# Opening of a cross-attention and expert layer: x in four transfers, weights asked for by ScalarE, mask sums and second q moved

**Trace summary.** How to read it: one execution, slowest core, us unless ns; L and a number is a source line. 1 busy time by engine, 2 the same in 40 slices (tenths; PEclk the granted TensorE clock), 3 DMA queues, 4 the chain that set the end, 5 groups by cost and what they waited for, 6 DMA issues and landing times.

```text
span 771.7 us, 14927 instructions
## 1 busy us (share of the span) xinstructions
PE 718.1 (93%) x5258; PEld 570.7 (74%) x5258; DVE 605.6 (78%) x1439; ACT 487.9 (63%) x821; POOL 236.3 (31%) x232
## 2 busy tenths in 40 slices
PE   7789999999999999898799998999999999999992
PEld 4445665656565656565678778999999999999992
DVE  6877897789779787973678965988888888888750
ACT  1678888778886888784313104666776766667651
POOL 6437606260253700002211010133333333333313
PEclk9999999999999999999889999999999999999997
DMA  7594455241460311002500016677777777767522
GB/s 258 159 243 130 106 148 128 74 119 35 139 160 26 107 42 42 16 14 83 190 1 29 27 42 205 217 207 214 205 208 209 199 209 203 213 194 197 158 42 28
DMA packets 78365, 100.82 MB, mean 131 GB/s; under 512 B 5728, under 2 KB 55264, under 8 KB 78304
## 3 DMA queue, kind: packets, MB, share of 16 engines
q1 hardware_dynamic: 72160, 91.65, 39.4%
q0 software_dynamic: 6144, 8.39, 6.1%
HBM read 82.20 MB, written 17.83 MB: 130 GB/s over the span
## 4 chain that ended last, share of the span: by engine, by line
PE 72%; DVE 11%; issue 6%; DMA 4%; POOL 2%; ACT 1%; SPq 1%; DVEq 0%; POOLq 0%; ACTq 0%
PE ps_t L1210 9%; PE ps_t L1288 7%; PE ps_u L1221 7%; PE ps_t L1289 7%; PE ps_t L1290 7%; PE ps_s L1200 5%; PE ps_s L1402 4%; PE ps_s L1404 4%; PE ps_s L1403 4%; PE ps_u L1288 2%; PE ps_u L1289 2%; PE ps_u L1290 2%; DMA ctx_sb<-in_ctxT 2%; PE ps_m L1243 2%; DVE pt L905 2%
## 5 line engine op out<-in xcount | busy, mean ns | idle before, releaser
L743 ACT ACTIVATE sp<-sp,mn 128x512 f32<-128x512 f32 x256 | 180.8, 720 | 56.5 <-DVE mn L897 55.2
L897 DVE CUSTOM_DVE_ANT_0 sp<-ps_s,am 128x512 f32<-128x512 f32 x256 | 171.9, 686 | 55.8 <-PE ps_s L1200 55.0
L1210 PEld LDWEIGHTS ps_t<-ident,sp 128*128 128x128 f32 x1024 | 123.7, 141 | 53.6 <-issue 25.6
L1210 PE MATMUL ps_t<-ident,sp 128*128 128x128 f32 x1024 | 155.5, 274 | 7.5 <-DVE pt L905 3.8
L1288 PE MATMUL ps_t<-x_hi,w_hi 128*128 128x256 f32 x384 | 110.6, 288 | 2.6 <-DVE x_lo L1136 2.6
L1289 PE MATMUL ps_t<-x_lo,w_hi 128*128 128x256 f32 x384 | 108.0, 281 | 0.0
L1290 PE MATMUL ps_t<-x_hi,w_lo 128*128 128x256 f32 x384 | 107.8, 281 | 0.0
L714 POOL DMA_INDIRECT xg<-xn_rows,idx x32 | 37.9, 1186 | 209.7 <-DVE wt L1131 204.9
L1200 PE MATMUL ps_s<-ks,qs 96*128 96x512 bf16 x256 | 97.3, 382 | 3.2 <-DMA ks<-k_parts 3.1
L750 ACT ACTIVATE pt<-ps_t 128x512 f32<-128x512 f32 x160 | 93.5, 584 | 9.1 <-PE ps_u L1221 8.6
L864 ACT ACTIVATE gl<-ps_t 128x256 f32<-128x256 f32 x96 | 36.8, 384 | 70.5 <-PE ps_t L1290 69.7
(11 more groups left out here) (214 smaller groups left out, 1458.0 us busy)
## 6 DMA issues: line engine op xcount, KB each, us to landing
raw<-in_WgT SPq DMA_DIRECT2D x32, 512.0 KB, 4.2
raw<-in_WuT SPq DMA_DIRECT2D x32, 512.0 KB, 3.8
wd<-in_WdT SPq DMA_DIRECT2D x32, 512.0 KB, 4.4
q_stacks<-parts SPq DMA_DIRECT2D x48, 128.0 KB
qs<-q_stacks SPq DMA_DIRECT2D x15, 384.0 KB, 4.4
mk<-in_mask SPq DMA_DIRECT2D x14, 256.0 KB, 6.2
k_parts<-parts SPq DMA_DIRECT2D x24, 128.0 KB
am<-in_adj SPq DMA_DIRECT2D x3, 1024.0 KB, 7.4
```

What stands on the lines that cost most here:

```text
L743: act.activation(sp[u % SP_RING][:, :], sp[u % SP_RING][:, :], ACT.Exp, bias=mn[:, u % SP_RING:u % SP_RING + 1], scale=-1.0).then_inc(s_ex ...
L897: dve.tensor_tensor_reduce(sp[u % SP_RING][:, :], ps_s[u % 3][:, :], am[b % 2][:, qt, :], 1.0, LARGEST, ALU.add, ALU.min, mn[:, u % SP_RIN ...
L1210: i = pe.transpose(ps_t[s % 3][:, P * qt:P * qt + P], sp[(4 * h + qt) % SP_RING][:, P * kt:P * kt + P], ident[:, :])
```

**Timings so far.**

- median of 3 runs: 776.36 us (772.66 to 777.68)
- profiled execution: its time, its span: 773.44 us, 771.7 us
- PE / DVE / ACT / POOL busy: 718.1 / 605.6 / 487.9 / 236.3 us
- first score matmul starts: 21.04 us
- PE busy in 0 to 21 us, 21 to 26 us, 26 to 40 us: 14.96, 3.94, 10.43 us
- PE busy in 56 to 80 us: 23.67 of 24.00 us

**Computes.**

```python
def heads(x, W, bias):                       # 16 heads of 16
    y = jnp.einsum('bse,ef->bsf', x, W.T) + bias
    return y.reshape(b, s, H, D).transpose(0, 2, 1, 3)
Q = heads(layernorm(x), Wq, bq); K = heads(ctx, Wk, bk); V = heads(ctx, Wv, bv)
scores = jnp.einsum('bhqd,bhkd->bhqk', Q, K) / sqrt(D) + adj
scores = jnp.where(mask == 0, -inf, scores)
weights = softmax(scores)
x = x + einsum('bhqk,bhkd->bhqd', weights, V) @ Wo.T + bo
...                                          # experts and shared expert
```

**Patch.** The first x comes in four transfers of one tile each, with a semaphore each; its statistics wait for each tile. A new semaphore counts the normed tiles of the first batch, and TensorE transposes tile by tile as they come, into both banks; q's first half of the contraction waits only for the first transposed half. ScalarE's queue asks for k's weights, the first context and q's weights, ahead of its program. The mask sums that VectorE makes move from steps -11 and -6 to -9 and 3. The second q moves from step -8 to 2, the second k from 2 to 4, and the first v from 5 to 6.

```diff
-         (-10, "sk", 0, "act", 3), (-9, "sk", 1, "act", 4), (-8, "q", 1, "dve", 0), (-7, "sq", 0, "act", 5),
-         (-6, "sq", 1, "act", 6)]
-START_LATER = [(2, "k", 1, "dve"), (5, "v", 0, "dve"), (8, "v", 1, "dve"), (11, "v", 2, "dve"), (14, "v", 3, "dve")]
+         (-10, "sk", 0, "act", 3), (-9, "sk", 1, "act", 4), (-7, "sq", 0, "act", 5), (-6, "sq", 1, "act", 6)]
+START_LATER = [(2, "q", 1, "dve"), (4, "k", 1, "dve"), (6, "v", 0, "dve"), (8, "v", 1, "dve"), (11, "v", 2, "dve"), (14, "v", 3, "dve")]
...
-            load_x(0)
-            sp.dma_start(wk[:, :, :], WkT.rearrange("(c p) f -> p c f", p=P)).then_inc(s_wk, 16)
-            load_ctx(0)
+            for t in range(QT):
+                sp.dma_start(x1[:, t, :], x_v[:, t, :]).then_inc(s_x0[t], 16)
...
-            sp.dma_start(wq[:, :, :], WqT.rearrange("(c p) f -> p c f", p=P)).then_inc(s_w, 16)
...
         def _(act):
+            act.dma_start(wk[:, :, :], WkT.rearrange("(c p) f -> p c f", p=P)).then_inc(s_wk, 16)
+            act.dma_start(ctx_sb[:, :, :], ctxT.rearrange("(c p) t -> p c t", p=P)[:, :, 0:S]).then_inc(s_cin, 16)
+            act.dma_start(wq[:, :, :], WqT.rearrange("(c p) f -> p c f", p=P)).then_inc(s_w, 16)
...
-                if t == QT - 1:
+                if n == 0:
+                    i.then_inc(s_xn0, 1)
+                elif t == QT - 1:
                     i.then_inc(s_xn, 1)
...
-                if s in (-11, -6):
-                    first_am(2 if s == -11 else 3)
+                if s == -9:
+                    first_am(2)
+                if s == 3:
+                    first_am(3)
...
-                            if which == 1:
+                            if which == 1 and b == 0:
+                                dve.wait_ge(s_x0[t], 16)
+                            elif which == 1:
                                 dve.wait_ge(s_x[b], 16)
...
+                if j.kind == "xT" and b == 0:
+                    if i:
+                        return
+                    for t in range(QT):
+                        pe.wait_ge(s_xn0, t + 1)
+                        for c in range(DC):
+                            last = pe.transpose(bank(job["xT", 0, c])[:, P * t:P * t + P], xn[:, t, P * c:P * c + P], ident[:, :])
+                            if t == QT - 1 and c < DC - 1:
+                                last.then_inc(s_m, 1)
...
+                            if j.kind == "q" and b == 0 and i == 0:
+                                wait_job(pe, "xT", 0, c)
                             last = pe.matmul(m[:, :], w[:, c, P * i:P * i + P], src[:, c, :], start=(c == 0), stop=(c == DC - 1))
```

More of the change, by code:

```diff
@@ L361, in build @@
         s_x = [sem(f"x_in{b}") for b in range(B)]
+        s_x0 = [sem(f"first_x_in{t}") for t in range(QT)]
+        s_xn0 = sem("first_tiles_normed")
         s_cin = sem("ctx_in")
@@ L450, in load_ctx @@
             def load_ctx(b):
-                if b:
-                    wait_job(sp, "v", b - 1, 3)
+                wait_job(sp, "v", b - 1, 3)
                 sp.dma_start(ctx_sb[:, :, :], ctxT.rearrange("(c p) t -> p c t", p=P)[:, :, S * b:S * b + S]).then_inc(s_cin, 16)
@@ L539, in _ @@
                 if b >= 0 and s % BATCH_STEPS == (31 if b == B - 1 else 44):
-                    sp.wait_ge(s_xn, norm_n[2, b] + 1)
+                    sp.wait_ge(s_xn, norm_n[2, b])
                     sp.dma_start(xn2_d.rearrange("(n p) d -> p n d", p=P)[:, QT * b:QT * b + QT, :], xn[:, :, :]).then_inc(s_xst, 16)
@@ L639, in add_bias @@
                     pool.wait_ge(s_ws, 16 * 3)
-                pool.wait_ge(s_xn, norm_n[1, b] + 1)
+                pool.wait_ge(*((s_xn, norm_n[1, b]) if b else (s_xn0, QT)))
                 for t in range(QT * b, QT * b + QT):
@@ L907, in statistics @@
             def statistics(n, b, t):
-                if n:
-                    dve.wait_ge(s_xn, n)
+                if n == 1:
+                    dve.wait_ge(s_xn0, QT)
+                elif n:
+                    dve.wait_ge(s_xn, n - 1)
                 dve.bn_stats(stats[:, t, :], x1[:, QT * b + t, :]).then_inc(s_bn, 1)
@@ L1228, in fill @@
                     pe.wait_ge(s_done[j.before.engine], j.before.done)
-                if j.kind in ("xT", "xn2T"):
-                    pe.wait_ge(s_xn, norm_n[1 if j.kind == "xT" else 2, b] + 1)
+                if j.kind == "xT" and b == 0:
[7 more added lines that the diff above has]
+                                last.then_inc(s_m, 1)
+                elif j.kind in ("xT", "xn2T"):
+                    pe.wait_ge(s_xn, norm_n[1 if j.kind == "xT" else 2, b])
                     for t in range(QT):
@@ L1233, in fill @@
                 if j.kind in "qk":
-                    if j.kind == "q":
+                    if j.kind == "q" and b:
                         wait_job(pe, "xT", b, 1)
```

**After the run.** Change in run time: +0.51%.

The changed kernel is slower: 777.88 us (median of 20 runs) against 773.81 us for the kernel before (median of 20), a ratio of 1.0051, 95% interval 1.0036 to 1.0066. That is 3.9 us (773.81 x 0.0051). The profiled execution took 779.18 us, its span is 777.4 us. The 776.36 us of the table before are the median of three runs; the twenty give 773.81 us.

The account below looks back on a forecast made before the run. The prediction took a chain of transfers and VectorE as the bound where the change acts. It summed 2.5 - 0.3 = 2.2 us gained, 776.36 - 2.2 = 774.2 us, and predicted 774.0 us, between 769.5 and 778.0 us.

Parts of the forecast that it names:

- The landing of x and context: Opening transfers: context lands later, 0.3 us allowed; x lands later too, but statistics by tile end before k's matmuls, costing nothing.
- The third mask sum: Between k's split and q's emptying: its removal takes 2.66 us off the chain, of which about 2.5 us is gained.
- q's fill ending near 13.4 us: Before q's emptying: q's fill begins about half of 1.09 us sooner, ending beside VectorE's end with k at 13.27 us.
- The work moved among the first scores: First scores: mask sums and second q cost VectorE about 0.8 + 0.7 us each, mostly covered by TensorE's 3.06 us wait.
- Kept to the end: From the opening to the kernel's end: the 2.2 us gain stays because TensorE's work follows behind that chain.
- The prediction's rival, slower: Opening: context lands 3 to 4 us later than 8.21 us, delaying every store; about 778 us, no chance of its own.

**Why the prediction was wrong.**

**The cause.** Forecast were 774.0 us and a gain of 2.2 us on the 776.36 us of three runs; beside the 773.81 us of twenty the kernel lost 3.9 us (ratio 1.0051, 1.0036 to 1.0066). The main cause is the second queue: k's weights, the first context and q's weights, asked for by ScalarE at the same time as x, made x's last tile land at 7.98 us, where all of x had been there by 4.66 us. With these three transfers alone put back behind x on SyncE's queue the ratio was 0.9992 (0.9970 to 1.0015), and the first score matmul started at 18.99 us instead of 23.38 us (21.04 us before the change). The move of the second q and of a mask sum among the first scores is a second cause: with these alone put back the ratio was 1.0012 (0.9993 to 1.0031). The two do not add up, and their times' intervals overlap; at the second batch's k projection, where the changed kernel is 4.45 us behind, putting back the queue takes away 3.09 us (60.47 - 57.38) and putting back the places 1.92 us (60.47 - 58.55).

**The landing of x and context.** The prediction allowed 0.3 us for the first context landing later, and held that statistics and k's matmuls hide x: "both end before k's matmuls do: nothing on the path". This is the step that failed first, and it failed in its sign: context landed sooner (k's fill, which waits for it, started at 6.68 instead of 8.26 us), and x became the path. No run shows the 0.3 us: with the one queue and the rest of the change k's fill started at 7.28 us, and with nothing left of the change but x in four transfers and the work by tile at 7.47 us; why context lands sooner there stays open. The norm of the last tile ended at 14.02 us (11.33 + 2.69), 5.4 us behind the end of k's fill (6.68 + 1.93), where it had ended at 10.04 us, beside it. The prediction said that x lands later, but not by how much: 0.5 MB of x stood on one queue and 1.05 MB on the other, and of the 1.63 MB that had moved by 7.98 us 1.57 MB were these. The Trainium skill says, in "DMA: Bandwidth & Descriptors", section "Issuing engines are not separate DMA queues", that transfers started by different engines run on the same 16 DMA engines and interleave, so that a second issuing engine saves only the asking. The trace agrees that they share: the asking of the four transfers of x was over at 2.61 us, and the last landed at 7.98 us with the second queue and by 5.02 us without it. What the second queue saved in asking for the context was 0.56 us (1.27 instead of 1.83 us).

**The third mask sum.** The prediction took it out of the chain ahead of q's emptying, for 1.13 + 0.84 + 0.69 = 2.66 us. It did leave the chain, but the term was mis-sized. The 1.13 us were read as waiting, and VectorE as done with k at 13.27 us; it was done at 14.47 us. The 1.13 us were the rest of VectorE's own last subtraction of k's split, which lasted 1.63 us while GpSimd made a mask sum, against 0.69 us for the same operation on q's parts with GpSimd idle. The timeline of the kernel before:

```profile
12.61 1.31 POOL L634 TENSOR_TENSOR am<-mk,am 128x512 f32<-128x512 f32 x1
12.84 1.63 DVE L985 TENSOR_TENSOR parts<-q,parts 128x512 bf16<-128x512 f32 x1
```

and of the changed kernel, where it came back:

```profile
15.96 1.49 POOL L632 TENSOR_TENSOR am<-mk,am 128x512 f32<-128x512 f32 x1
16.37 1.63 DVE L991 TENSOR_TENSOR parts<-q,parts 128x512 bf16<-128x512 f32 x1
```

What the move itself takes off the chain is the sum's own 1.53 us. The half of this step that rests on q's fill ending near 13.4 us holds only without the second queue: there it ended at 12.96 us, and in the changed kernel at 18.97 us. Without the second queue q's emptying started at 13.41 instead of 15.86 us, but only 1.47 us of these 2.45 us came from the mask sum; 0.77 us came from k's split no longer running beside GpSimd's mask sum, and 0.21 us from its starting sooner. GpSimd's mask sum then fell on the split of q, whose first subtraction took 1.63 us instead of 0.69 us. So it is luck that the 2.05 us gained there at the first score lie close to the 2.2 us that were forecast.

**The work moved among the first scores.** The prediction let the 3.06 us that TensorE stood waiting for `ks` (k's stacks, loaded back from DRAM for the ninth score) cover the second q and the mask sum there: "I take back nothing". Failed. From the first score to the ninth it took 9.27 us before, the wait included, and 12.26 us after, with no wait for `ks` left. The work was counted by engine, but it is a chain: mask sum, fourth score's mask add, emptying of q, then the second k in the same PSUM bank, then the fifth score, with TensorE standing 2.32 us. With filler matmuls that kept the clock at 1.00 the stretch took 10.57 us: so about 1.30 us is what the chain cost beyond the covered wait, and 1.69 us went with the clock. Without the second queue the stretch took 13.56 us, at a granted clock that fell to 0.58 in 18 to 21 us, and the 2.05 us gained at the first score were gone by the ninth.

**The clock was not in the sum.** After TensorE stood waiting 3.19 us for the normed x, its granted clock went from 1.00 to 0.50 (12 to 18 us), and after it stood 2.32 us for the second k to 0.60 in 30 to 33 us; q's fill took 3.64 us at the lower level. With filler matmuls in these waits the clock stayed at 1.00, the fill took 1.96 us, and the ninth score came 2.71 us sooner, half of the 5.33 us lost there. The time of that kernel, 1.0024 (0.9996 to 1.0051), is too scattered to show the share by itself. The Trainium skill, in "TensorE: Matmul & The Clock Gate", section "What's actually happening", says that the clock has two levels, of which the lower is the one without activity, and the two durations of the same fill fit that.

**Kept to the end.** The prediction held that a gain at the first score is kept because TensorE's work follows behind that chain. It was not: the kernel without the second queue reached the first score 2.05 us sooner than before, the second batch's k projection 1.36 us later, and its time is the same within its interval. The loss was kept in the main: 4.45 us at the second batch's k projection, 3.9 us in the times. The prediction's rival, slower, had context landing 3 to 4 us late; the time it gave, about 778 us, lies close to the measured 777.88 us by luck: x landed 3.3 us late instead, and the 778 us were reckoned from 776.36 and not from 773.81 us.

**What to carry to other kernels.**

Moving transfers to a second issuing engine changes who lands first, not how much the transfers move: before doing it, name the transfer whose data the longest chain of small operations hangs on, and keep it ahead of the others in one queue. Work moved into the shadow of a wait is free only if it shares no buffer, and no engine's order, with what follows; follow the moved work to whoever waits for it and do not just add it up by engine. When an opening leaves TensorE standing, look at the granted clock of the next stretch: here half of the 5.33 us lost at the ninth score was that.

**What the runs showed of the hardware that was not expected.**

A wait's length alone did not tell whether the clock falls. In the kernel before TensorE stood waiting 3.06 us for ks and the clock stayed at 1.00 in 27 to 33 us. With the second q and the mask sums back in their old places it stood waiting 2.75 us for the same `ks`, and the clock was 0.59 in the next 3 us (33 to 36 us). In the kernel without the second queue but with the rest of the change the longest wait just ahead was 1.94 us, in a stretch of 3 us (15 to 18 us) with 0.75 us of matmuls, and the clock was 0.58 in the next 3 us.

VectorE's subtraction of 128 x 512 elements took 1.63 us beside GpSimd's mask sum and 0.69 us without it. The Trainium skill, in "SBUF — State Buffer", section "SBUF: two separate sides", tells of a pair of ports that GpSimd and VectorE share, held by one of them for a whole instruction. The trace of before agrees: GpSimd's sum ended at 13.92 us (12.61 + 1.31), and VectorE's operation 0.55 us later, at 14.47 us. In the changed kernel it is the same: 17.45 us (15.96 + 1.49) and 18.00 us (16.37 + 1.63).
